# A four-layer network with routed experts and a state scan: scatters paced by steps, expert weights loaded in the attention, whole 128-row blocks in the gated experts, one projection from turned rows

## The chip, the cores and the metric

The program runs on one core of a Trainium2 chip. The metric is the device time of one execution in microseconds (us).

## The reference, cut to what matters

The input is 8 sequences of 256 tokens with 128 numbers each: 2048 tokens, 16 tiles of 128 rows, four chunks of 512. Four layers follow one another, each of the form

```
xn = layernorm(x)
x  = x + attention(xn) + ffn(xn)
```

The layers differ in both parts:

```
layer 0: 16-head attention            | routed light and heavy attention
layer 1: attention with taylor_exp    | 8 experts, top 2, gated:
                                      |   (silu(t @ w1[e]) * (t @ w3[e])) @ w2[e],  176 wide
layer 2: rope attention, 16 heads     | 8 experts, top 2: relu(h @ W1[e]) @ W2[e],  512 wide
layer 3: selective state scan:        | three blocks of quantised linear layers with LoRA
  proj = silu(conv(x)) @ W_x.T        |
  B, C = proj[..., :16], proj[..., 16:32]
  dt   = softplus(proj[..., 32:] * W_dt + b_dt)
  h    = exp(dt * A) * h + (x * dt) * B;  y = h . C
```

In the Taylor attention the exponential of a score s is replaced by a polynomial of second degree, so that the rows of scores need no maximum.

## The kernel before

The kernel is a chain of stages. Each stage is one block of code for every engine, and `signals` (L75 to L82) closes it: SyncE clears the stage's semaphores one after the other and a barrier of all engines follows. So a stage ends with whichever of its engines ends last, and SyncE's loads count as well.

*Normalisation* (`layer_norm_stage`, L107 on) runs once a layer: VectorE takes mean and variance, TensorE turns the normed tiles (L150), ScalarE saves the turned rows to `xnT` (L159). Beside this, SyncE loads the weights of the layer, in the order of a list that the program's end holds for each layer (L2145 for layer 1, L2165 for layer 2), and waits for all of them (L117 is the load's line). Layer 1 has 12 loads there and layer 2 eight; the experts' `up` and `down` are among them. In layer 3 the list holds no experts.

*Gate* (`gate_stage`, from L1369): TensorE multiplies with the router (L1386); VectorE and ScalarE choose two experts for each token and work out, for each token, the two rows of the table `slots` in DRAM into which it goes. `slots` has 39 tiles of 128 rows, each tile for one expert; `tile_expert_int` says which.

*Taylor attention* (`taylor_attention_stage`) has 32 steps, each with scores (L1210), the polynomial, and products with the values (L1233), on two buffers of each kind; other small jobs (projections ahead of a group of heads, the turning of results, output) stand in an order that `taylor_jobs` writes down for every step. `scores_ready` counts the steps whose scores TensorE has made. ScalarE's line L1282 squares the scores of a step, two calls a step, and VectorE's L1318 copies a job's keys, 256 columns, out of PSUM. GpSimd sends the tokens out beside the steps: `send_rows` (L1482) is an indirect DMA that scatters one tile of 128 tokens, with a weight and a number beside each (130 columns), into `slots`; 32 of these are issued in a row, as there are 16 tiles and two experts for each token. SyncE waits for all 32 in `load_first_chunks` (L1486) and then loads the first three chunks of four tiles of `slots` into the ring from which the experts read.

*Experts* (`sparse_experts_stage`, L1495 to L1648) runs once in layer 1 with `gated=True` and once in layer 2 with `gated=False`. It goes through the 39 tiles. For tile i TensorE turns the rows (L1538), reads the tile's expert into a register (`value_load`, L1548) and multiplies with `up` at that register's place (L1552); in the gated form ScalarE takes the SiLU of the first 176 columns (L1590) and VectorE multiplies that with the other 176 (L1629) into `hid`. TensorE turns `hid` (L1560), VectorE saves the turned block to `hid_T` (L1638), and TensorE multiplies with `down` (L1569); ScalarE weights the result (L1600) and GpSimd scatters it (L1607). On TensorE the three parts belong to three tiles: turn of tile i+1, up of i, turn of hidden of i-1, down of i-2. The 176 hidden columns are handled as a block of 128 and one of 48: `widths = (P, L1_H - P)`. So the second transpose makes 48 rows, VectorE copies 128 rows and then 48 rows, and the second down weight load has 48 rows. `FC_SAVES` says that two copies count as one save in the gated form.

*Preparation of the scan* (`ssm_prepare_stage`, L1655 to L1791): TensorE multiplies the normed rows with `w_in` (L1682), VectorE and GpSimd do the convolution, and ScalarE saves it through SiLU as `xs`. TensorE makes `projT` (33 rows: 16 of B, 16 of C, one of dt, 2048 columns; L1698), which ScalarE saves (L1738). Then B is made once more with its columns the other way around, by 32 matmuls with `xs` as the weights (L1703), into the PSUM bank 7, which VectorE copies to `b_cols`; then dt is spread over the 256 channels by 8 matmuls of 512 columns (L1711), in two halves m = 0 and 1 on four banks each; the last one of m = 0 uses bank 7 and waits for the copy. VectorE adds the bias (L1781) and folds (`scalar_tensor_tensor` with -1 and min) for either half; ScalarE takes exponential and logarithm (L1747 among them), and VectorE's last instruction of a half is L1789.

Names in the profile are those of the buffer's first use: `queryT` in the experts stands for `row_T`, `silu` and `hid`, `values` for `hid_T`; `probsT`, `values` and `probs` in the Taylor stage are its own blocks. A matmul of fp32 operands shows as two passes, so the counts of TensorE's rows are twice those of the code.

## Time and profile before

| | |
|---|---|
| median of three runs | 1910.08 us (1907.47 to 1913.40) |
| the profiled execution | 1910.69 us |
| its span | 1908.9 us |
| mean granted TensorE clock (1.00 is 2.4 GHz) | 0.909 |
| busy share: TensorE, VectorE, ScalarE, GpSimd | 83%, 62%, 53%, 19% |

The stretches of the stages from layer 1 on, as the barriers in the trace show them (us from the start of the span), with the granted clock where it matters:

| stage | from | to | us | clock |
|---|---|---|---|---|
| normalisation, layer 1 | 750.99 | 767.59 | 16.60 | 0.50 |
| gate, layer 1 | 767.59 | 787.52 | 19.93 | 0.50 |
| Taylor attention | 787.52 | 1077.15 | 289.63 | 0.98 |
| gated experts | 1077.15 | 1165.47 | 88.32 | 0.89 |
| normalisation, layer 2 | 1165.47 | 1183.26 | 17.79 | |
| gate, layer 2 | 1183.26 | 1203.72 | 20.46 | |
| rope attention | 1203.72 | 1403.0 | 199.28 | |
| experts of layer 2 | 1403.0 | 1513.88 | 110.88 | |
| normalisation, layer 3 | 1513.88 | 1526.03 | 12.15 | |
| preparation of the scan | 1526.03 | 1610.83 | 84.80 | 0.71 |
| scan | 1610.83 | 1820.60 | 209.77 | |
| feed-forward of layer 3 | 1820.60 | 1908.9 | 88.30 | |

The span is what the profiler saw of the engines; the execution's own time is 1.8 us longer. Since a barrier stands between two stages, the shares of the whole span tell little, and each stage is read by itself: which engine or queue ends last in it, and what that one waited for. In the tables of rows, `PEq` or `POOLq` as a releaser is the engine's own instruction queue, and `PEld` is TensorE's loading of weights, which can run beside a matmul.

### The profile page before, as it was taken

Reading aid. Unit: us, or ns where it says so; the run is one execution under the profiler, and the core shown is the slowest. Engines: PE = TensorE matmul, PEld = TensorE weight load, DVE = VectorE, ACT = ScalarE, POOL = GpSimd, SP = SyncE. Lnnn points to the kernel's source line nnn. Section 1 sums busy time; section 2 is a strip of 40 time slices with the busy share of each in tenths; the row PEclk is TensorE's granted clock in tenths of the full one; section 3 lists DMA queues with packets and bytes.
Section 4 is the critical chain, followed back from the end, with each engine's and each line's share of the span. In section 5 each row is a group of like instructions: output and inputs, shape, how many; then the busy total and the mean of one; then the engine's idle time right before and its main releaser. Section 6 shows DMA issues by size and latency. Waiting matters only on the chain. (4 is left out here: it accounts for less than half of the span.)

```text
span 1908.9 us, 32052 instructions
## 1 busy us (share of the span) xinstructions
PE 1586.0 (83%) x10934; PEld 1109.8 (58%) x10934; DVE 1179.1 (62%) x3072; ACT 1003.2 (53%) x2670; POOL 368.9 (19%) x381
## 2 busy tenths in 40 slices
PE   3799999679999996699999892699889454999955
PEld 2577777446666664478777672455557323555533
DVE  5699997557777776445454344666623544778864
ACT  2488887436666665254454341044444243999921
POOL 1000000000000000330000151543214200878800
PEclk9899999869999998699999995799989775999976
DMA  4000000030000002110000024000011201333200
GB/s 132 1 1 2 1 1 1 23 109 1 1 1 1 1 1 90 36 42 1 1 1 1 26 63 153 12 15 13 27 29 51 88 3 20 85 84 84 83 1 22
DMA packets 43789, 62.50 MB, mean 33 GB/s; under 512 B 7384, under 2 KB 29728, under 8 KB 42816
## 3 DMA queue, kind: packets, MB, share of 16 engines
q1 hardware_dynamic: 39088, 51.08, 9.0%
q0 software_dynamic: 4544, 9.38, 1.4%
q8 instruction: 93, 1.52, 0.3%
q14 instruction: 64, 0.52, 0.1%
HBM read 49.88 MB, written 15.75 MB: 34 GB/s over the span
## 5 line engine op out<-in xcount | busy, mean ns | idle before, releaser
L562 ACT ACTIVATE probs<-psum_all,pair_negmax 128x256 f32<-128x256 f32 x512 | 235.8, 473 | 160.5 <-DVE pair_negmax L661 88.6
L1908 POOL TENSOR_TENSOR weighted<-state,c_all 128x512 f32<-128x512 f32 x128 | 160.1, 1275 | 123.8 <-DVE state L1918 99.6
L1918 DVE TENSOR_TENSOR_SCAN state<-decay,psum_all 128x512 f32<-128x512 f32 x128 | 148.9, 1207 | 44.1 <-PE psum_all L1837 44.0
L661 DVE TENSOR_REDUCE pair_negmax<-psum_all 128x2 f32<-128x512 f32 x192 | 123.7, 686 | 66.8 <-PE psum_all L477 66.8
L687 DVE TENSOR_SCALAR probs<-probs,pair_recip 128x256 f32<-128x256 f32 x512 | 146.2, 350 | 4.5
L1607 POOL DMA_INDIRECT found<-values,dest x78 | 74.5, 955 | 377.2 <-ACT values L1600 368.9
L477 PE MATMUL psum_all<-keys,queryT 64*128 64x256 f32 x1024 | 144.1, 400 | 2.5 <-ACT probs L562 2.5
L573 ACT ACTIVATE probsT<-psum_all 128x512 f32<-128x512 f32 x256 | 140.1, 611 | 0.7 <-PE psum_all L488 0.5
L502 PE MATMUL psum_all<-probsT,values 128*64 128x256 f32 x1024 | 138.8, 392 | 0.0
L488 PE MATMUL psum_all<-ident,probs 128*128 128x128 f32 x1024 | 133.1, 273 | 2.8 <-ACT probsT L573 1.9
L488 PEld LDWEIGHTS psum_all<-ident,probs 128*128 128x128 f32 x1024 | 119.1, 141 | 18.1 <-issue 4.4
L477 PEld LDWEIGHTS psum_all<-keys,queryT 64*128 64x128 f32 x1024 | 92.6, 190 | 54.4 <-issue 46.4
L1847 PE MATMUL psum_all<-weighted,ident 128*128 128x512 f32 x256 | 124.2, 610 | 0.0
L1889 ACT ACTIVATE parts<-xdtT,b_cols 128x256 f32<-128x256 f32 x256 | 108.6, 500 | 0.0
L562 ACT ACTIVATION_READ_ACCUMULATOR probs<-psum_all,pair_negmax 128x1 f32 x512 | 103.7, 203 | 0.0
L996 ACT ACTIVATE keys<-psum_all 128x1024 f32<-128x1024 f32 x64 | 62.0, 1021 | 76.5 <-PE psum_all L952 76.5
L1062 DVE TENSOR_REDUCE queryT<-psum_all 128x4 f32<-128x1024 f32 x64 | 77.6, 1221 | 26.8 <-PE psum_all L942 26.8
L1233 PE MATMUL psum_all<-values 128*128 128x65 f32 x768 | 92.7, 270 | 0.0
L1837 PEld LDWEIGHTS psum_all<-ident,parts 128*128 128x128 f32 x512 | 61.4, 147 | 51.7 <-ACT parts L1889 32.6
L1233 PEld LDWEIGHTS psum_all<-values 128*128 128x128 f32 x768 | 90.8, 192 | 0.0
L1895 ACT ACTIVATE decay<-dt,a_neg 128x510 f32<-128x510 f32 x128 | 84.7, 713 | 0.0
L1837 PE MATMUL psum_all<-ident,parts 128*128 128x128 f32 x512 | 72.1, 286 | 14.1 <-ACT parts L1889 12.6
(355 smaller groups left out, 3187.7 us busy)
## 6 DMA issues: line engine op xcount, KB each, us to landing
c_all<-c_rows SPq DMA_DIRECT2D x64, 256.0 KB, 3.3
slots<-slot_fill_dram SPq DMA_DIRECT2D x2, 2535.0 KB, 14.3
ring<-slots SPq DMA_DIRECT2D x18, 260.0 KB, 2.8
keys<-found SPq DMA_DIRECT2D x16, 256.0 KB, 4.5
up<-up_dram SPq DMA_DIRECT2D x1, 2048.0 KB, 9.1
down<-down_dram SPq DMA_DIRECT2D x1, 2048.0 KB, 13.5
up<-up_dram SPq DMA_DIRECT2D x1, 1408.0 KB, 8.7
found<-values,dest POOLq DMA_INDIRECT x78, 2.2
```

Source lines behind the costliest of these rows:

```text
L477: last = nc.tensor.matmul(k.psum[score_bank(u, j)][:, SEQ * t:SEQ * (t + 1)], k.queryT[rows, p, P * t:P * (t + 1)], k.keysT[rows, p, :], s ...
L488: last = nc.tensor.transpose(k.psum[TA + j][:, SEQ * kt + P * t:SEQ * kt + P * (t + 1)], k.probs[:, 2 * (u % PAIR_BUF) + j, t, P * kt:P * ...
L502: last = nc.tensor.matmul(k.psum[OB][HD * j:HD * (j + 1), 0:SEQ], c.value(q, 2 * p + j, kt), k.probsT[:, 2 * (u % PAIR_TBUF) + j, kt, :], ...
L562: nc.scalar.activation(k.probs[:, 2 * (u % PAIR_BUF) + j, t, :], k.psum[score_bank(u, j)][:, SEQ * t:SEQ * (t + 1)], ACT.Exp, bias=k.pair_ ...
L573: nc.scalar.activation(k.probsT[:, 2 * (u % PAIR_TBUF) + j, :, :].rearrange("p a n -> p (a n)"), k.psum[TA + j][:, :], ACT.Copy)\
L661: nc.vector.reduce_max(k.pair_negmax[:, u % 2, SUB * j:SUB * (j + 1)], src, AXX, negate=True).then_inc(s.negmax_ready, 1)
L687: nc.vector.tensor_scalar(piece, piece, k.pair_recip[:, u % 2, i:i + 1], None, ALU.mult).then_inc(s.probs_normed, 1)
L1233: last = nc.tensor.matmul(ob[:, 2 * V1 * t + V1 * j:2 * V1 * t + V1 * (j + 1)], kernel[:, at:at + P], w.values1[:, q % 2, kt, h, :], start ...
L1837: last = nc.tensor.transpose(k.psum[u % PARTS_RING][:, P * j:P * (j + 1)], w.parts[:, r % 2, j, P * m:P * (m + 1)], k.ident[:, :])
L1847: nc.tensor.matmul(k.psum[acc(q, m)][:, :], k.ident[:, :], w.weighted[:, u % RING, :], start=(n == 0), stop=(n == L3_N - 1)).then_inc(s.su ...
L1908: nc.gpsimd.tensor_tensor(w.weighted[:, u % RING, :], w.state[:, u % RING, :], w.c_all[:, u // L3_DC % C_RING, :], ALU.mult)\
L1918: nc.vector.tensor_tensor_scan(w.state[:, u % RING, :], w.decay[:, u % L3_RING, :, :].rearrange("p b n -> p (b n)"), k.psum[u % PARTS_RING ...
```

## The change

Four things are done.

1. `up` and `down` leave the lists of the normalisation in layers 1 and 2. They become `w.expert_loads`, which SyncE issues at the start of `load_first_chunks` in the attention stage, and it waits for them there, ahead of the wait for the scattered rows.
2. In the Taylor attention GpSimd sends four tiles at once; before each of the other 28 scatters it waits for the scores of one more step.
3. In the gated experts the hidden block is padded with zeros to 256 columns, by one memset for which TensorE waits at the stage's start (a new semaphore, `padded`). Both transposes then make 128 rows, VectorE saves both with one copy of 256 columns, and both down weight loads have 128 rows. The buffers of layer 1's experts are made 256 wide for this.
4. In the preparation of the scan the 32 matmuls for B's columns go, with their copy. The dt matmuls follow `projT` directly. Behind them TensorE turns the first 16 rows of `projT`, 128 columns at a time, into bank 4, which the first bias addition has set free, and VectorE copies that to `b_cols` behind its two folds.

```diff
 def taylor_attention_stage(...):
...
                 for t in range(2 * TILES):
+                    if t >= 4:
+                        pool.wait_ge(s.scores_ready, t - 3)
                     send_rows(nc, k, w, s, t)
...
 def load_first_chunks(nc, k, w, sp, s):
 
+    for dst, name in w.expert_loads:
+        nc.sync.dma_start(dst, k.dram[name]).then_inc(s.weights_loaded, 16)
+    sp.wait_ge(s.weights_loaded, 16 * len(w.expert_loads))
     sp.wait_ge(s.rows_sent, 16 * 2 * TILES)
...
 def sparse_experts_stage(nc, k, w, gated):
...
-    widths = (P, L1_H - P) if gated else (P,) * L2_FC
...
+                if gated:
+                    pe.wait_ge(s.padded, 1)
                 turn_row(0)
...
-                            pe.wait_ge(s.hidden_saved, FC_SAVES[gated] * (j - 1))
+                            pe.wait_ge(s.hidden_saved, (j - 1))
                         for f in range(FC):
-                            last = nc.tensor.transpose(k.psum[4 + j % 2][0:widths[f], P * f:P * (f + 1)], w.hid[:, j % 2, P * f:P * f + widths[f]],
+                            last = nc.tensor.transpose(k.psum[4 + j % 2][:, P * f:P * (f + 1)], w.hid[:, j % 2, P * f:P * (f + 1)],
                                                        k.ident[:, :])
...
-                            last = nc.tensor.matmul(k.psum[6 + j % 2][:, 0:P], w.hid_T[0:widths[f], j % 2, P * f:P * (f + 1)],
-                                                    w.down[0:widths[f], bass.ds(experts[j] * (FC * P) + P * f, P)], start=(f == 0), stop=(f == FC - 1))
+                            last = nc.tensor.matmul(k.psum[6 + j % 2][:, 0:P], w.hid_T[:, j % 2, P * f:P * (f + 1)],
+                                                    w.down[:, bass.ds(experts[j] * (FC * P) + P * f, P)], start=(f == 0), stop=(f == FC - 1))
...
+                if gated:
+                    nc.vector.memset(w.hid[:, :, L1_H:2 * P], 0.0).then_inc(s.padded, 1)
...
-                        nc.vector.tensor_tensor(w.hid[:, i % 2, :], w.silu[:, i % 2, :], k.psum[2 + i % 2][:, L1_H:2 * L1_H], ALU.mult)\
+                        nc.vector.tensor_tensor(w.hid[:, i % 2, 0:L1_H], w.silu[:, i % 2, :], k.psum[2 + i % 2][:, L1_H:2 * L1_H], ALU.mult)\
...
-                        if gated:
-                            for f in range(FC):
-                                nc.vector.tensor_copy(w.hid_T[0:widths[f], j % 2, P * f:P * (f + 1)], k.psum[4 + j % 2][0:widths[f], P * f:P * (f + 1)])\
-                                    .then_inc(s.hidden_saved, 1)
-                        else:
-                            nc.vector.tensor_copy(w.hid_T[:, j % 2, :], k.psum[4 + j % 2][:, :]).then_inc(s.hidden_saved, 1)
+                        nc.vector.tensor_copy(w.hid_T[:, j % 2, 0:FC * P], k.psum[4 + j % 2][:, 0:FC * P]).then_inc(s.hidden_saved, 1)
...
 def ssm_prepare_stage(...):
...
-                for t in range(TILES):
-                    for m in range(L3_DC):
-                        last = nc.tensor.matmul(k.psum[7][:, L3_N * t:L3_N * (t + 1)], w.xs[:, m, P * t:P * (t + 1)], w.w_x[:, m, 0:L3_N],
-                                                start=(m == 0), stop=(m == L3_DC - 1))
-                last.then_inc(s.b_made, 1)
                 pe.wait_ge(s.proj_saved, CHUNKS)
                 for m in range(L3_DC):
                     for g in range(CHUNKS):
-                        if m == 0 and g == CHUNKS - 1:
-                            pe.wait_ge(s.b_saved, 1)
                         last = nc.tensor.matmul(k.psum[4 * (1 - m) + g][:, :], w.w_dt[:, m, :], w.projT[:, CHUNK * g:CHUNK * (g + 1)], start=True, stop=True)
                     last.then_inc(s.dt_made, 1)
+                pe.wait_ge(s.dt_biased, 1)
+                for t in range(TILES):
+                    last = nc.tensor.transpose(k.psum[4][:, L3_N * t:L3_N * (t + 1)], w.projT[0:L3_N, P * t:P * (t + 1)], k.ident[0:L3_N, 0:L3_N])
+                last.then_inc(s.b_made, 1)
...
-                dve.wait_ge(s.b_made, 1)
-                nc.vector.tensor_copy(w.b_cols[:, :, :].rearrange("p t n -> p (t n)"), k.psum[7][:, 0:L3_N * TILES]).then_inc(s.b_saved, 1)
                 for m in range(L3_DC):
...
+                dve.wait_ge(s.b_made, 1)
+                nc.vector.tensor_copy(w.b_cols[:, :, :].rearrange("p t n -> p (t n)"), k.psum[4][:, 0:L3_N * TILES])
...
-        use_experts_buffers(k, w, L1_H)
+        use_experts_buffers(k, w, 2 * P)
+        w.expert_loads = ((w.up[:, :], "up1"), (w.down[:, :], "down1"))
...
-            (w.w_out[:, :, :], "w_out1"), (w.router[:, :], "router1"), (w.up[:, :], "up1"), (w.down[:, :], "down1"),
-            (w.causal[:, :], "causal"), (k.counting[:, :], "counting"), (k.routing[:, :], "routing"))]
+            (w.w_out[:, :, :], "w_out1"), (w.router[:, :], "router1"), (w.causal[:, :], "causal"), (k.counting[:, :], "counting"), (k.routing[:, :], "routing"))]
```

The queue of SyncE in layer 1, from the end of the normalisation's loads to the first chunks of the ring, was this before (a branch at the end of a block shows the last wait of that block; the barriers' own rows are left out):

```order
L117 DMA w_out<-w_out_dram 128x1024
L117 DMA router<-router_dram 128x8
L117 DMA up<-up_dram 128x2816
L117 DMA down<-down_dram 128x2048
L117 DMA causal<-causal_dram 128x384
L117 DMA counting<-counting_dram 128x256
L117 DMA routing<-routing_dram 128x215
L110 UNCONDITIONAL_BRANCH [waits weights_loaded]
...
L1490 DMA ring<-slots 128x4x130 [waits rows_sent]
L1490 DMA ring<-slots 128x4x130 x2
```

and is this now (the lines of the changed program are numbered a little differently):

```order
L116 DMA w_out<-w_out_dram 128x1024
L116 DMA router<-router_dram 128x8
L116 DMA causal<-causal_dram 128x384
L116 DMA counting<-counting_dram 128x256
L116 DMA routing<-routing_dram 128x215
L109 UNCONDITIONAL_BRANCH [waits weights_loaded]
...
L1490 DMA up<-up_dram 128x2816
L1490 DMA down<-down_dram 128x2048
L1494 DMA ring<-slots 128x4x130 [waits rows_sent,weights_loaded]
L1494 DMA ring<-slots 128x4x130 x2
```

The two loads moved past the two barriers that enclose the gate, and the first chunk of the ring now waits for them as well as for the scattered rows.

VectorE in the gated experts, for the first tiles (`queryT` is `hid`, `values` is `hid_T`), before:

```order
L1629 TENSOR_TENSOR queryT<-queryT,psum_all 128x176 x2
L1638 COPY values<-psum_all 128x128
L1638 COPY values<-psum_all 48x128
L1629 TENSOR_TENSOR queryT<-queryT,psum_all 128x176
L1638 COPY values<-psum_all 128x128
L1638 COPY values<-psum_all 48x128
```

and now, with the stage's first instruction, the memset:

```order
L1628 MEMSET queryT 128x2x80
L1621 TENSOR_TENSOR queryT<-tile_expert,ring 128x4
L1624 SCALAR_TENSOR_TENSOR dest<-queryT,ring 128x4
L1636 TENSOR_TENSOR queryT<-queryT,psum_all 128x176 x2
L1643 COPY values<-psum_all 128x256
L1636 TENSOR_TENSOR queryT<-queryT,psum_all 128x176
```

The two copies of each tile became one, and nothing else of VectorE's order in the loop moved.

TensorE in the preparation of the scan, before:

```order
L1682 MATMUL psum_all<-xnT,w_in 128x512 x16
L1687 MATMUL psum_all<-lora_a,lora_b 128x128 x6
L1692 MATMUL psum_all<-ident,linear 128x128 x6
L1698 MATMUL psum_all<-xs,w_x 33x512 x8
L1703 MATMUL psum_all<-w_x,xs 128x16 x32
L1711 MATMUL psum_all<-projT,w_dt 128x512 x8
```

and now:

```order
L1684 MATMUL psum_all<-xnT,w_in 128x512 x16
L1689 MATMUL psum_all<-lora_a,lora_b 128x128 x6
L1694 MATMUL psum_all<-ident,linear 128x128 x6
L1700 MATMUL psum_all<-xs,w_x 33x512 x8
L1706 MATMUL psum_all<-projT,w_dt 128x512 x8
L1710 MATMUL psum_all<-ident,projT 128x16 x16
```

The 32 matmuls ahead of the dt matmuls are gone, and 16 transposes stand behind them.

## Rows read from the trace of the kernel before

**Rows 1.** Timeline 750 to 768: start, us, engine, line, operation, tiles, [idle before, releaser].

```profile
756.57 0.54 SPq L117 DMA_DIRECT2D routing<-routing_dram  x1
...
761.61 0.60 ACT L159 ACTIVATE xnT<-psum_all 128x512 f32<-128x512 f32 x1 [0.43 <-PE psum_all L150]
...
767.62 0.56 PE L1386 MATMUL psum_all<-router,xnT 128*128 128x8 f32 x2 [6.06 <-PEq L82]
```

**Rows 2.** DMA issues of the same stretch: tiles, queue, count, KB each, us to landing.

```profile
w_out<-w_out_dram SPq DMA_DIRECT2D x1, 512.0 KB, 5.3
...
routing<-routing_dram SPq DMA_DIRECT2D x1, 107.5 KB, 9.9
```

**Rows 3.** Timeline 1165 to 1184, normalisation of layer 2.

```profile
1176.08 0.60 ACT L159 ACTIVATE xnT<-psum_all 128x512 f32<-128x512 f32 x1 [0.43 <-PE psum_all L150]
...
1183.30 0.99 PE L1386 MATMUL psum_all<-router,xnT 128*128 128x8 f32 x4 [7.26 <-PEq L82]
```

**Rows 4.** Timeline 1513 to 1527, normalisation of layer 3.

```profile
1524.50 0.60 ACT L159 ACTIVATE xnT<-psum_all 128x512 f32<-128x512 f32 x1 [0.43 <-PE psum_all L150]
1526.03 0.15 POOL L1671 MEMSET padded<- 128x48 f32 x1 [27.51 <-POOLq L82]
```

**Rows 5.** Line L1590, 1078 to 1143: count, ns least/median/most, first and last start.

```profile
L1590 ACT ACTIVATE queryT<-psum_all x38: 317/318/318, 1079.8 to 1142.7; 128x176 f32<-128x176 f32 x38
```

**Rows 6.** Timeline 1122 to 1127, two tiles of the gated experts.

```profile
1122.67 0.47 DVE L1638 COPY values<-psum_all 128x128 f32<-128x128 f32 x2
...
1124.65 0.32 PEld L1552 LDWEIGHTS psum_all<-up,queryT 128*128 128x128 f32 x2
...
1126.17 0.47 DVE L1638 COPY values<-psum_all 128x128 f32<-128x128 f32 x2
```

**Rows 7.** Groups by form, 1092 to 1143: busy, mean ns of one, idle before, releaser.

```profile
L1569 PEld LDWEIGHTS psum_all<-down,values 48*128 48x128 f32 x58 | 8.5, 184 | 3.5
...
L1538 PEld LDWEIGHTS psum_all<-ident,ring 128*128 128x128 f32 x30 | 4.2, 139 | 3.6
L1560 PEld LDWEIGHTS psum_all<-ident,queryT 128*48 128x48 f32 x30 | 3.1, 103 | 4.7 <-issue 4.7
```

**Rows 8.** Timeline 1570 to 1600, preparation of the scan.

```profile
1570.99 9.33 PE L1703 MATMUL psum_all<-w_x,xs 128*128 128x16 f32 x64
...
1571.10 0.59 ACT L1738 ACTIVATE projT<-psum_all 33x512 f32<-33x512 f32 x1 [1.12 <-PE psum_all L1698]
...
1580.16 10.12 PE L1711 MATMUL psum_all<-projT,w_dt 128*128 128x512 f32 x16
...
1586.88 2.35 DVE L1781 TENSOR_SCALAR dt<-psum_all,b_dt 128x2048 f32<-128x2048 f32 x1 [6.10 <-PE psum_all L1711]
...
1599.92 2.29 DVE L1789 SCALAR_TENSOR_TENSOR dt<-dt,xdt 128x2048 f32<-128x2048 f32 x1 [3.68 <-ACT xdt L1747]
```

**Rows 9.** Line L1482, 780 to 840: the scatters of layer 1, columns as in rows 5.

```profile
L1482 POOL DMA_INDIRECT slots<-probs,slot x32: 954/958/1508, 790.3 to 831.3; - x32
```

**Rows 10.** Timeline of ScalarE in the Taylor attention: one operation of four steps.

```profile
819.90 1.51 ACT L1282 ACTIVATE values<-psum_all 128x768 f32<-128x768 f32 x2 [0.89 <-PE psum_all L1210]
...
827.92 1.51 ACT L1282 ACTIVATE values<-psum_all 128x768 f32<-128x768 f32 x2 [0.89 <-PE psum_all L1210]
...
854.33 1.51 ACT L1282 ACTIVATE values<-psum_all 128x768 f32<-128x768 f32 x2 [0.89 <-PE psum_all L1210]
...
862.35 1.51 ACT L1282 ACTIVATE values<-psum_all 128x768 f32<-128x768 f32 x2 [0.89 <-PE psum_all L1210]
```

**Rows 11.** Line L1318 in the Taylor attention, columns as in rows 5.

```profile
L1318 DVE COPY probsT<-psum_all x16: 414/415/416, 790.4 to 1031.6; 128x256 f32<-128x256 f32 x16
```

**Rows 12.** Line L1548, TensorE's queue, 1092 to 1143, columns as in rows 5.

```profile
L1548 PEldq TENSOR_LOAD <-tile_expert_int x30: 298/407/490, 1092.5 to 1142.3; - x30
```

**Rows 13.** Windows: stretch, its length, PE, PEld, DVE, ACT, POOL, clock, DMA, GB/s.

```profile
1565.70:1576.00 10.30, 10.30 (x58) 6.23 (x56) 0.00 (x0) 3.88 (x6) 0.00 (x0) 1.00 0.10 13
1576.00:1586.20 10.20, 10.20 (x28) 6.66 (x28) 0.42 (x1) 0.00 (x0) 0.00 (x0) 0.50 0.00 0
```

14 lines of the change are left out of this document (7 added, 7 removed).

## The prediction

> **What bounds the kernel now.** The program is one chain of stages with a barrier between each two, so I read the timeline at the stage boundaries first, then in each stage that the diff touches the wait that ends last.
>
> In the normalisation of layer 1 the compute is done when ScalarE's last copy ends at 761.61 + 0.60 = 762.2 us; TensorE's next matmul, behind the barrier, starts at 767.6 [rows 1]. In between only the queue of SyncE is open: its twelfth load, routing, is issued at 756.57 [rows 1] and lands 9.9 us later, at 766.5 [rows 2], 1.1 us ahead of the matmul. Loads ahead of the big ones land sooner (w_out after 5.3 us, [rows 2]). Layer 2 shows the same gap: copy over at 1176.08 + 0.60 = 1176.7, next matmul at 1183.3 [rows 3]. Layer 3 loads no experts, and there the next stage starts at 1526.03, 0.9 us behind the last copy's end (1524.50 + 0.60 = 1525.1) [rows 4]: that is the barrier alone.
>
> In the gated experts the time is a loop over two tiles, not one engine. 38 Silu calls start between 1079.8 and 1142.7: 62.9 / 37 = 1.70 us a tile [rows 5]. VectorE's two copies of a tile end at 1122.67 + 0.47 = 1123.14; TensorE's queue, which waited for them ahead of its down matmuls, then goes through registers and the expert's number, and the weight load of the next up matmul starts at 1124.65; matmul, Silu and product follow, and the copies end again at 1126.17 + 0.47 = 1126.64 [rows 6]. That is 1.51 + 1.99 = 3.50 us for two tiles. The array has gaps of its own: the 58 weight loads of 48 rows have 3.5 us of idle time before them and the 30 row transposes behind them 3.6 us [rows 7], (3.5 + 3.6) / 30 = 0.24 us a tile, so that both limits lie near 1.7.
>
> In the preparation of the scan, 64 matmul passes for B (9.33 us from 1570.99) stand between the last copy of projT (1571.10 + 0.59 = 1571.7) and the 16 passes for dt (from 1580.16); VectorE starts on the first half of dt at 1586.88 [rows 8]. From there VectorE and ScalarE alternate up to the barrier.
>
> **The change, part by part.** Times are sums against the profiled execution's 1910.69 us, which lies 0.6 us above the median of the runs shown (1910.08) and inside their spread.
>
> 1. *Weights moved into the attention (both layers with experts).* SyncE's two last-landing transfers leave the normalisation. What stays lands under the compute: in layer 1 seven loads up to 758.6 or soon after, and three small ones which now follow at once; in layer 2 six that are smaller still. So each stage should end as layer 3's does: 762.2 + 0.9 = 763.1 instead of 767.6, a gain of 4.5 us, and 1176.7 + 0.9 = 1177.6 instead of 1183.3, a gain of 5.7 us. Together **-10.2 us**. The two transfers are issued at the attention's start, where SyncE has nothing else to do; the ring's first chunks, queued behind the new wait, need all scattered rows anyway. If the cover were gone, a layer would pay back its 4.5 or 5.7 us. Ends: 0 and -10.2.
>
> 2. *Scatters paced.* Four go at once, the others one per step; the 28 waits stand on GpSimd, which has nothing else behind them. Where all 32 scatters run at once (790.3 to 831.3 us, 958 ns each, [rows 9]) the step from 819.90 to 827.92 takes 8.02 us; the like step without any, 854.33 to 862.35, takes 8.02 us as well [rows 10]. There is nothing to win: **0 us**. The last scatter waits for the scores of step 28 of 32, four steps of 6 to 8 us before the end, more than its landing and the three ring loads need. Ends: 0, and the price of the slow rival below.
>
> 3. *Gated experts in whole blocks.* All loads now have 128 rows, so the array's 0.24 us a tile should go. But the loop of two tiles stays. It loses what two copies in one instruction save: 0.47 becomes 0.415, a 128x256 copy [rows 11], so 0.06; and, by an estimate, half of the 3.6 / 30 = 0.12 us that each row transpose waits [rows 7], as the up matmul stands right behind it, 0.06. Two tiles at the mean, 3.41 - 0.12 = 3.29 us, are 1.64 a tile. The queue's share holds a read of the expert's number of 298 to 490 ns, median 407 [rows 12]; at its shortest the loop is 3.18, 1.59 a tile. I take 1.61 in 39 tiles: 39 x 0.09 = 3.5, less 0.25 for the new memset that TensorE waits for first. **-3.3 us**. Ends: 0 if the queue alone sets the pace, 39 x 0.24 = 9.4 if the array does.
>
> By the Trainium skill ("TensorE: Matmul & The Clock Gate", on LDWEIGHTS), a weight load takes time by its columns and the row count does not matter. The lengths agree with that: 184 ns with 48 rows; 103 ns for 48 columns and 139 for 128 [rows 7]. The idle time before the 48-row loads does not: 3.5 us in 58. By the rule alone the change removes nothing and adds (139 - 103) x 39 = 1.4 us of loading.
>
> 4. *B's columns from turned rows.* The 32 matmuls (64 passes) go; the dt passes can start when projT is saved, 1571.7 + 0.15. The clock granted is 1.00 up to 1576.0 and 0.50 from there to 1586.2 [rows 13]. The 16 dt passes took 10.12 us, 6.04 of them at half clock and 4.08 at full: (6.04 / 2 + 4.08) / 16 = 0.44 us a pass at full clock. Eight of them end 8 x 0.44 + 0.2 later, at 1575.6; VectorE starts there instead of at 1586.88: **-11.3 us**. At half clock (0.89 us a pass) the second half of dt ends at 1571.85 + 16 x 0.89 = 1586.1, where VectorE now takes it up after the first half's sum (2.35 us) and fold (about the 2.29 us of a product of that shape), 4.6 us after 1586.88, at 1591.5 [rows 8]: -5.4. I take full clock, as the array had it from 1565.7 and long passes take the place of the short ones that stood ahead of the fall. The 16 new transposes come behind the dt passes and the copy (0.415 us, as in [rows 11]) behind the folds, where VectorE has 3.68 us idle for ScalarE's logarithm [rows 8]: hidden. Ends: -5.4 and -11.3.
>
> Sum: -10.2 + 0 - 3.3 - 11.3 = -24.8; 1910.7 - 24.8 = **1885.9 us**. Later stages only start earlier. Where the granted clock changes depends on the moment, so 3 us either way are open.
>
> **Rivals.**
> - *The array, not the loop, sets the gated tiles.* For it: its gaps come before every 48-row load. Against: the copies' end and the next up load follow each other in the same pattern in each tile. Then part 3 gives 9.4 - 0.25: 1880.0 us.
> - *The 48-row gaps are free and the queue sets the pace.* By the rule of the skill above there is nothing to win either. Then part 3 gives between 0 and +1.7: 1889.2 to 1890.9 us.
> - *dt at half clock*: part 4 gives -5.4: 1891.8 us. Against it: the array works without a pause now.
> - *Slower: scatters hold up steps.* GpSimd and VectorE block each other, the burst hid in the idle first steps, and paced scatters hit 28 full ones. Price: 28 x (0.96 busy + 0.30 to the next) = 35 us; 1885.9 + 35 = 1921 us. It decides the sign once a scatter costs a step over 0.9 us. Against: the step of 8.02 us with scatters is as full as the one without [rows 10]. The Trainium skill ("Advanced Engine Details and Errata", on GPSIMD) has the two engines share a read and a write interface, in conflict with VectorE instructions that read two SBUF inputs; this trace shows no such cost beside the scatters.
> - *The moved loads gate what they left*: instruction code or the small loads arrive late, and part 1 gives half: 1891 us.
>
> **How the numbers follow.** Forecast 0.56; array 0.12; no gain in part 3 0.13; half clock 0.10; part 1 halved 0.05; slow scatters 0.02; no difference, the freed time turning up as waits elsewhere, 0.02. The likeliest is 1885.9 us, its own range 1882 to 1890. The whole range, 1878 to 1892, takes in all but the slow cases and sums of several. About 0.3% (5.7 us) is what a measurement here can tell from no change. Faster by more: 0.96; within: 0.02; slower: 0.02.
>
> **What would show it.** In the changed profile: the gate's first matmul 1 us behind ScalarE's last copy in layers 1 and 2, the two weight loads issued at the attention's start; attention steps of 8.02 and 7.23 us as before with single scatters beside them; no idle time before the down weight loads and 1.55 to 1.65 us between Silu calls; VectorE's first dt instruction 4 us behind projT's last copy, at a granted clock of 1.00. A normalisation that still waits for a load, Silu calls at 1.70 or below 1.5, or dt at 0.50 would each show its step wrong.

## The result and the profile after

The changed kernel takes **1879.91 us** in the median of 9 runs (1877.78 to 1892.62; the longest lies outside the range of the forecast), the kernel before 1913.40 in the median of 10 runs beside it (1907.47 to 1916.92): a ratio of 0.9834, 95% interval 0.9814 to 0.9854. The forecast was 1885.9 with a range of 1878 to 1892. The profiled execution took 1880.36 us (span 1878.6, granted clock 0.913) where that of before took 1910.69.

Between the barriers of the two traces, one profiled execution of each kernel, the time went like this. The last column is the change of the time that the stage spends with the granted clock at 0.50.

| stage | before | after | change | of it at half clock |
|---|---|---|---|---|
| layer 0, five stages | 750.98 | 749.71 | -1.27 | +14.0 |
| normalisation, layer 1 | 16.59 | 12.14 | -4.45 | -4.5 |
| Taylor attention | 289.62 | 291.34 | +1.72 | +4.2 |
| gated experts | 88.33 | 83.92 | -4.41 | -3.5 |
| normalisation, layer 2 | 17.79 | 12.14 | -5.65 | -5.7 |
| rope attention | 199.30 | 198.03 | -1.27 | -1.3 |
| experts of layer 2 | 110.86 | 111.83 | +0.97 | +1.0 |
| preparation of the scan | 84.80 | 73.02 | -11.78 | -11.1 |
| scan | 209.99 | 210.58 | +0.59 | +0.9 |
| feed-forward, with the last barrier | 88.07 | 83.49 | -4.58 | -11.7 |

(The two gates and the last normalisation differ by 0.2 us in all. In layer 0, which no edit touches, most of the added half-clock time lies where it costs nothing: the second stage takes 36.18 us with 4.5 of it and 36.07 with 15.6.) The four stages that the prediction names give -4.45 - 5.65 - 4.41 - 11.78 = -26.3 us; it had -10.2 - 3.3 - 11.3 = -24.8. The other -4 us are the feed-forward, which no edit touches, less small differences. The Taylor attention's +1.72 us are mostly the 1.25 us of its third step, for which see the second experiment.

Normalisation, in the timeline of the changed kernel (start, duration, engine, line):

```profile
760.34 0.60 ACT L158 ACTIVATE xnT<-psum_all 128x512 f32<-128x512 f32 x1 [0.43 <-PE psum_all L149]
...
761.90 6.97 PE L1387 MATMUL psum_all<-router,xnT 128*128 128x8 f32 x32 [1.61 <-PEq L81]
...
1167.68 0.60 ACT L158 ACTIVATE xnT<-psum_all 128x512 f32<-128x512 f32 x1 [0.43 <-PE psum_all L149]
...
1169.25 2.06 PE L1387 MATMUL psum_all<-router,xnT 128*128 128x8 f32 x9 [1.61 <-PEq L81]
```

and the two loads in the attention that follows the gate:

```profile
up<-up_dram SPq DMA_DIRECT2D x1, 1408.0 KB, 5.9
down<-down_dram SPq DMA_DIRECT2D x1, 1024.0 KB, 8.5
```

The gate's first matmul now stands 0.96 us behind ScalarE's last copy (761.90 against 760.34 + 0.60), where it stood 5.4 behind it [rows 1], and in layer 2 0.97, where it was 6.6 [rows 3]. The loads land 5.9 and 8.5 us after their issue, at the head of a stage in which SyncE then waits for the scatters for 240 us.

The gated experts, SiLU calls and the weight loads by their forms (1086 to 1137 us), with the up loads of the kernel before (1092 to 1143 us) last:

```profile
L1595 ACT ACTIVATE queryT<-psum_all x39: 317/317/318, 1075.6 to 1136.2; 128x176 f32<-128x176 f32 x39
```

```profile
L1574 PEld LDWEIGHTS psum_all<-down,values 128*128 128x128 f32 x127 | 16.7, 192 | 0.0
...
L1557 PEld LDWEIGHTS psum_all<-up,queryT 128*128 128x128 f32 x62 | 9.2, 188 | 7.2 <-issue 7.0
L1565 PEld LDWEIGHTS psum_all<-ident,queryT 128*128 128x128 f32 x63 | 8.9, 141 | 8.4 <-issue 4.8 <-DVE queryT L1636 0.3
...
L1541 PEld LDWEIGHTS psum_all<-ident,ring 128*128 128x128 f32 x30 | 4.3, 143 | 0.0
```

```profile
L1552 PEld LDWEIGHTS psum_all<-up,queryT 128*128 128x128 f32 x60 | 10.3, 211 | 0.0
```

From the first of 39 calls to the last are 60.6 us, 1.595 a tile where it was 1.70 [rows 5]. The idle time before the down loads and before the row transposes is gone (0.0, against 3.5 and 3.6 in [rows 7]). What is new is 7.2 us before the up loads, which waited for nothing before; the loads for the hidden transposes have 8.4 us, about as they had.

The preparation of the scan:

```profile
1556.22 0.59 ACT L1737 ACTIVATE projT<-psum_all 33x512 f32<-33x512 f32 x1 [1.13 <-PE psum_all L1700]
...
1556.86 7.13 PE L1706 MATMUL psum_all<-projT,w_dt 128*128 128x512 f32 x16 [0.68 <-ACT projT L1737]
...
1560.60 2.35 DVE L1778 TENSOR_SCALAR dt<-psum_all,b_dt 128x2048 f32<-128x2048 f32 x1 [15.73 <-PE psum_all L1706]
...
1563.93 1.16 PE L1710 MATMUL psum_all<-ident,projT 16*128 16x16 f32 x16
...
1569.79 0.42 DVE L1783 COPY b_cols<-psum_all 128x256 f32<-128x256 f32 x1
...
1573.64 2.29 DVE L1788 SCALAR_TENSOR_TENSOR dt<-dt,xdt 128x2048 f32<-128x2048 f32 x1 [3.35 <-ACT xdt L1746]
```

and the window around the dt matmuls (columns as in [rows 13]):

```profile
1550.50:1567.60 17.10, 13.90 (x46) 5.26 (x44) 6.93 (x4) 5.78 (x7) 0.00 (x0) 1.00 0.06 8
```

VectorE's first dt instruction starts 3.8 us behind projT's last copy (1560.60 against 1556.22 + 0.59), where it was 15.2 [rows 8], and the granted clock is 1.00 through the dt matmuls. B's copy waits for nothing, and VectorE has 3.35 us left before the logarithm is ready.

### The profile page after: what moved, and what is told of

Same layout as the page of the kernel before. It is cut to its first block and busy times, and to the rows that moved or that the text cites. A ratio compares the mean times of both kernels' runs of the same rounds, so it can differ in the third digit from the quotient of the medians.

```text
span 1878.6 us, 31923 instructions
## 1 busy us (share of the span) xinstructions
PE 1564.5 (83%) x10886; PEld 1096.3 (58%) x10886; DVE 1176.6 (63%) x3034; ACT 999.2 (53%) x2670; POOL 368.0 (20%) x381
## 5 line engine op out<-in xcount | busy, mean ns | idle before, releaser
L1061 DVE TENSOR_REDUCE queryT<-psum_all 128x4 f32<-128x1024 f32 x64 | 77.6, 1221 | 24.7 <-PE psum_all L941 24.7
```

## The experiments

Their times are compared with runs of the kernel before on the same chip; where a stage's length decides, it is read between the barriers of the trace, as in the table above.

**One edit at a time.** Each of four kernels is the kernel before with one part of the change.

*The weights alone*:

```diff
+    for dst, name in w.expert_loads:
+        nc.sync.dma_start(dst, k.dram[name]).then_inc(s.weights_loaded, 16)
+    sp.wait_ge(s.weights_loaded, 16 * len(w.expert_loads))
     sp.wait_ge(s.rows_sent, 16 * 2 * TILES)
```

> Only the experts' weights are moved into the attention; the rest is as before. Theory: SyncE's queue alone ended the two normalisations, so they go from 16.59 and 17.79 us to 12.14 each, 10.1 us in all, and nothing else pays for it: 1900.6 us where before has 1910.7. Rival: the transfers at the attention's start hold up what stands there, and the Taylor stage (289.6 us) or the rope attention (199.3 us) is longer by over 1 us. On the feed-forward, 88.1 us before and 83.5 in the changed kernel, which no edit touches: if the clock's moments make the difference, its length here goes with its time at half clock (59.8 us before, 48.1 after), wherever between 83 and 89 us that lies; if one of the edits makes it, it is 83.5 in that edit's run alone.

Measured: normalisations of 12.15 and 12.05 us, 10.2 us less than in the kernel before; Taylor attention 288.55, rope attention 198.97, so the attention pays nothing. The gain depends on what it is counted from: in the next three kernels, which leave the loads where they were, the two normalisations take 16.20 to 16.66 and 16.66 to 17.15 us, so that the edit is worth 8.7 to 10.2 us. The ratio is 0.9949 (0.9928 to 0.9969), 9.8 us of 1913. In the profiled execution the preparation of the scan (87.62 us where before has 84.80) and the feed-forward (93.96, with 70.1 us at half clock, where before has 88.07) are longer, though neither was touched. The feed-forward lies outside the 83 to 89 us that were expected, though its half-clock time is as long as it is.

*The pacing alone*:

```diff
                 for t in range(2 * TILES):
+                    if t >= 4:
+                        pool.wait_ge(s.scores_ready, t - 3)
                     send_rows(nc, k, w, s, t)
```

> Only the scatters are paced. Theory: no step is longer or shorter for it, 8.02, 7.23, 7.43 and 11.75 us as before, and the whole is within 0.3% of before. The third step (7.16 us before, 8.41 in the changed kernel) is set by the clock alone: it is 8.41 where the granted clock falls to 0.50 beside it and 7.16 where it stays at 1.00. Rival: a scatter that meets a full step costs it, and the third step is 8.4 here at a granted clock of 1.00; with 28 such scatters the Taylor stage would be longer by 1 us or more.

Measured: ratio 1.0003 (0.9982 to 1.0024), Taylor attention 288.51 us. ScalarE's squares, one pair a step, which mark the third step and the fourth, in this kernel and then in the changed one:

```profile
805.15 1.51 ACT L1284 ACTIVATE values<-psum_all 128x768 f32<-128x768 f32 x2 [3.35 <-PE psum_all L1212]
...
812.31 1.51 ACT L1284 ACTIVATE values<-psum_all 128x768 f32<-128x768 f32 x2 [1.10 <-PE psum_all L1212]
...
819.74 1.51 ACT L1284 ACTIVATE values<-psum_all 128x768 f32<-128x768 f32 x2 [0.89 <-PE psum_all L1212]
```

```profile
800.04 1.51 ACT L1283 ACTIVATE values<-psum_all 128x768 f32<-128x768 f32 x2 [3.47 <-PE psum_all L1211]
...
808.45 1.51 ACT L1283 ACTIVATE values<-psum_all 128x768 f32<-128x768 f32 x2 [1.10 <-PE psum_all L1211]
...
815.88 1.51 ACT L1283 ACTIVATE values<-psum_all 128x768 f32<-128x768 f32 x2 [0.89 <-PE psum_all L1211]
```

The third step is 812.31 - 805.15 = 7.16 us here and 808.45 - 800.04 = 8.41 in the changed kernel; the next one takes 7.43 in both. The windows of that step in the two kernels, and in the kernel before (in order: this one, changed, before; the granted clock is the third number from the end):

```profile
805.15:812.31 7.16, 7.12 (x61) 5.25 (x62) 4.41 (x11) 3.86 (x7) 1.12 (x1) 1.00 0.04 12
```

```profile
800.04:808.45 8.41, 8.41 (x61) 6.30 (x62) 4.29 (x11) 3.97 (x8) 1.02 (x1) 0.82 0.03 10
```

```profile
805.32:812.48 7.16, 7.12 (x61) 5.25 (x62) 4.40 (x11) 3.86 (x8) 5.63 (x6) 1.00 0.15 49
```

The granted clock is 1.00 in this one and 0.82 in the changed kernel. The kernel with the whole blocks alone, which does not pace, has a third step of 8.11 us at a granted clock of 0.85. So the 1.25 us go with the clock and not with the scatters. Six scatters in the step of before (5.63 us of GpSimd) left it at 7.16 as well: a scatter costs a step nothing, and the pacing gains nothing either.

*The whole blocks alone*:

```diff
-                        if gated:
-                            for f in range(FC):
-                                nc.vector.tensor_copy(w.hid_T[0:widths[f], j % 2, ...
+                        nc.vector.tensor_copy(w.hid_T[:, j % 2, 0:FC * P], ...
```

> Only the gated experts' blocks are made whole. Theory: the loop of two tiles gets shorter, SiLU calls come every 1.59 to 1.62 us where they came every 1.70, and the experts' stage of layer 1 goes from 88.3 to 84 to 85 us: 3.5 to 4.4 us less in the whole. Rival, the array's gaps alone: 1.46 a tile and 79 us for the stage. Rival, nothing but the clock made the stage shorter: 1.70 a tile in the stretch at full clock.

Measured: SiLU calls from 1079.6 to 1140.2 us, 60.6 / 38 = 1.595 a tile, as in the changed kernel; the stage 84.73 us. The whole came to 0.9981 of before (0.9961 to 1.0002), 3.6 us, which is not clear of no difference: for this edit the stage and the tile speak, not the whole.

*B's columns alone*:

```diff
-                for t in range(TILES):
-                    for m in range(L3_DC):
-                        last = nc.tensor.matmul(k.psum[7][:, L3_N * t:L3_N * (t + 1)], w.xs[...
...
+                for t in range(TILES):
+                    last = nc.tensor.transpose(k.psum[4][:, L3_N * t:L3_N * (t + 1)], w.projT[...
```

> Only B's columns come from turned rows. Theory: the preparation goes from 84.8 us to 73 where the clock stays at 1.00 through the dt matmuls, and to 79 where it falls to 0.50 before them; VectorE's first dt instruction stands 4 us behind the last copy of projT in the one case and 7 to 8 in the other. Total 1899 (1898 to 1905). Rival: the changed kernel's 11.8 us hang on the other edits' shift of the moment, and here the preparation stays above 79.

Measured: preparation 73.05 us, ratio 0.9929 (0.9904 to 0.9954), 13.6 us. The other edits are not needed for it; 11.75 us of the profiled execution's gain lie in this stage and 4.6 in the feed-forward, which took 83.50 us. It did so in this one of the four kernels alone, which by the expectation of the first would make this edit its cause; the part on the feed-forward comes back to that.

**What in the whole blocks pays.** Two kernels take one half of that edit back from the changed kernel.

```diff
-                            last = nc.tensor.matmul(..., w.hid_T[:, j % 2, P * f:P * (f + 1)], w.down[:, ...
+                            last = nc.tensor.matmul(..., w.hid_T[0:widths[f], j % 2, P * f:P * (f + 1)], w.down[0:widths[f], ...
```

> The changed kernel, but the second down matmul's weight load has 48 rows again; transposes and the one copy stay whole. Theory (loop of two tiles, of which the one copy gave 0.055 us and the array's vanished gaps the rest of 0.21): SiLU calls every 1.66 to 1.68 us at full clock where the changed kernel has 1.595, idle time before the 48-row loads again. Rival, the array's gap adds to each tile in full: 1.70 or more. Rival, the copy alone made the difference: 1.60.

```diff
-                        nc.vector.tensor_copy(w.hid_T[:, j % 2, 0:FC * P], k.psum[4 + j % 2][:, 0:FC * P]).then_inc(s.hidden_saved, 1)
+                        for f in range(FC):
+                            nc.vector.tensor_copy(w.hid_T[:, j % 2, P * f:P * (f + 1)], k.psum[4 + j % 2][:, P * f:P * (f + 1)])...
```

> The changed kernel, but VectorE saves the turned hidden block with two copies of 128x128 again. Theory: 0.055 us more in the loop of two tiles, 1.62 us a tile at full clock where the changed kernel has 1.595. Rival, the copies' end paces the tiles and the array's gaps gave nothing: back to 1.70. Rival, the array alone: 1.595.

Each of these two ran once (1886.89 and 1885.62 us), and the tile is what they are read for. Measured, in the kernel with the 48-row load, the SiLU calls as a group, two of them in the timeline, and weight loads by form:

```profile
L1596 ACT ACTIVATE queryT<-psum_all x39: 317/318/318, 1075.0 to 1139.1; 128x176 f32<-128x176 f32 x39
```

```profile
1108.34 0.32 ACT L1596 ACTIVATE queryT<-psum_all 128x176 f32<-128x176 f32 x1 [0.32 <-PE psum_all L1558]
...
1110.05 0.32 ACT L1596 ACTIVATE queryT<-psum_all 128x176 f32<-128x176 f32 x1 [0.32 <-PE psum_all L1558]
```

```profile
L1575 PEld LDWEIGHTS psum_all<-down,values 48*128 48x128 f32 x50 | 7.4, 184 | 3.0
...
L1542 PEld LDWEIGHTS psum_all<-ident,ring 128*128 128x128 f32 x26 | 3.6, 139 | 3.1
```

and the SiLU calls of the kernel with two copies:

```profile
L1596 ACT ACTIVATE queryT<-psum_all x39: 317/317/318, 1075.8 to 1137.2; 128x176 f32<-128x176 f32 x39
```

With 48 rows in that one load a tile takes 64.1 / 38 = 1.69 us again, in steady running 1.71 (1108.34, 1110.05), as in the kernel before, although transposes and copy stay whole, and the idle time of 3.0 and 3.1 us before the 48-row loads and the row transposes is back. With two copies it takes 61.4 / 38 = 1.616. So of 0.105 us a tile the load's rows carry nearly all, and the copy some 0.02. The theory had 1.66 to 1.68 for the first; the rival with the array's gap in full fits better. For the second it had 1.62, and that came.

Why the kernel before runs at 1.71 shows in one stretch of 30 us at full clock, 1100 to 1130 us (busy time of PE first, with its passes in brackets): before, with 48 rows in the load, and changed.

```profile
1100.00:1130.00 30.00, 30.00 (x159) 21.18 (x158) 13.99 (x62) 14.74 (x53) 17.01 (x18) 1.00 0.25 72
```

```profile
1100.00:1130.00 30.00, 30.00 (x159) 21.22 (x159) 13.28 (x46) 14.91 (x54) 17.19 (x18) 1.00 0.20 63
```

```profile
1100.00:1130.00 30.00, 29.69 (x168) 20.98 (x167) 13.22 (x45) 13.92 (x55) 17.33 (x19) 1.00 0.21 67
```

Before and with 48 rows TensorE has no idle time at all, at 159 passes; changed, it has 0.31 us and 168 passes. A tile has nine passes: one for the turned rows, two of up, one for each hidden transpose, four of down. Busy time alone does not tell whether the array was held up by itself, so here are the passes of down, of the next turned rows and of the next up, with 48 rows and then changed (the line for down gives all four passes the shape of the first):

```profile
1110.07 0.80 PE L1575 MATMUL psum_all<-down,values 128*128 x4
...
1110.80 0.33 PE L1542 MATMUL psum_all<-ident,ring 128*128 128x128 f32 x1
...
1110.97 0.76 PE L1558 MATMUL psum_all<-up,queryT 128*128 x2
```

```profile
1110.29 0.61 PE L1574 MATMUL psum_all<-down,values 128*128 x4
...
1110.73 0.27 PE L1541 MATMUL psum_all<-ident,ring 128*128 128x128 f32 x1
...
1111.01 0.85 PE L1557 MATMUL psum_all<-up,queryT 128*128 x2
```

From the first pass of down to the turned rows it is 0.73 us with a 48-row load among them and 0.44 with whole ones; from the turned rows to up it is 0.17 and 0.28. In the starts of single passes, from 1100 to 1130 us, the mean distances within down and to the turned rows are 0.112, 0.205, 0.213 and 0.202 us with the 48-row load, before as well, and 0.112 each with whole ones. In both kernels with 48 rows the up pass stands 0.164 to 0.169 us behind the turned rows in every tile, so it waits for nothing that varies, and a tile's nine distances add up to 1.71 or 1.72. In the changed kernel that distance is 0.21 to 0.35 us: the up load waits there for TensorE's queue. So the array was the bound before, with pauses around the 48-row loads that stand inside its busy time, and now the loop is.

The Trainium skill ("Perfetto Trace Analysis", on identifying the most contended engine) has it that matmul busy time is no good measure of the distance to the peak, and takes the arithmetic done and the busy share of the weight loads instead. The trace agrees on the first: 30.00 us busy in a kernel that did 5% fewer passes in them. The passes, which stand for the arithmetic, show the difference; the weight loads, 21.18 and 20.98 us, hardly do.

**Is it now the loop?** The changed kernel, with the expert's number read behind the up matmul:

```diff
                                          start=True, stop=True).then_inc(s.up_made, 1)
+                        if i + 1 < N:
+                            experts[i + 1] = read_expert(i + 1)
```

> The changed kernel, and TensorE reads the next tile's expert right behind the up matmul, while it would wait for the hidden block, and no longer ahead of the next up matmul; in both experts' stages. Theory: the read of 0.30 to 0.41 us leaves the loop of two tiles, so a gated tile takes 1.40 to 1.45 us where it took 1.595, the stage 77 to 79 us where it took 83.9; in layer 2 the loop has the same read, and its stage (111.8 us) gets shorter by up to 39 x 0.15 = 5.9 us, or by nothing if the array sets the pace there. Rival: the array sets the pace at 1.595, or the read is hidden in the queue, and neither stage changes by 1 us.

Measured, SiLU calls as a group and singly, and the loads for the hidden transposes:

```profile
L1599 ACT ACTIVATE queryT<-psum_all x39: 317/318/318, 1077.5 to 1134.3; 128x176 f32<-128x176 f32 x39
```

```profile
1086.14 0.32 ACT L1599 ACTIVATE queryT<-psum_all 128x176 f32<-128x176 f32 x1 [0.26 <-PE psum_all L1559]
...
1087.51 0.32 ACT L1599 ACTIVATE queryT<-psum_all 128x176 f32<-128x176 f32 x1 [0.26 <-PE psum_all L1559]
```

```profile
L1569 PEld LDWEIGHTS psum_all<-ident,queryT 128*128 128x128 f32 x52 | 5.2, 140 | 10.8 <-issue 10.8
```

A gated tile takes 56.8 / 38 = 1.494 us, 0.10 less than in the changed kernel; some of the first come 1.37 us apart (1086.14, 1087.51), later ones 1.50. So the read was in the loop. By the starts of its passes 1.37 us is what whole blocks take when none of the nine waits; the prediction's rival had 9.4 / 39 = 0.24 us a tile from the array, which would be 1.46. The gain is less than expected, since the read now holds up the next thing in TensorE's queue: the loads for the hidden transposes have 10.8 us of idle time before them, and in the trace they start just behind the read's last register operation. The stage took 81.28 us where it took 83.92; in layer 2 nothing came of it (112.52 and 111.83). Even so the whole kernel takes 1889.64 us in the median, 10 more than the changed one: in its trace preparation (75.06) and feed-forward (91.97) ran more at half clock.

**Place or work, in the preparation.** The 32 matmuls of before, behind dt:

```diff
-                    last = nc.tensor.transpose(k.psum[4][:, L3_N * t:L3_N * (t + 1)], w.projT[...], k.ident[...])
+                    for m in range(L3_DC):
+                        last = nc.tensor.matmul(k.psum[4][:, L3_N * t:L3_N * (t + 1)], w.xs[...], w.w_x[:, m, 0:L3_N], ...
```

> The changed kernel, but B's columns are made by the 32 matmuls of before, put where the 16 transposes stand, behind the dt matmuls. Theory: the gain of this edit comes from the place and not from the cheaper work: 64 passes of 0.145 us end 9.3 us behind the dt matmuls, about when VectorE gets to its copy, and the preparation stays within 1 us of the changed kernel's 73.0. Rival: the work itself counts, and the preparation is longer by 4 us or more. The feed-forward's length is again open between 77.7 and 88.2 us and goes with its time at half clock, 44.4 to 65.3 us.

Measured, in the timeline of the preparation:

```profile
1560.87 2.35 DVE L1780 TENSOR_SCALAR dt<-psum_all,b_dt 128x2048 f32<-128x2048 f32 x1 [15.79 <-PE psum_all L1706]
...
1564.10 10.18 PE L1711 MATMUL psum_all<-w_x,xs 128*128 128x16 f32 x64
...
1574.32 0.42 DVE L1785 COPY b_cols<-psum_all 128x256 f32<-128x256 f32 x1 [4.18 <-PE psum_all L1711]
...
1574.74 2.28 DVE L1790 SCALAR_TENSOR_TENSOR dt<-dt,xdt 128x2048 f32<-128x2048 f32 x1
```

The matmuls take 10.18 us, where they took 9.33 ahead of dt [rows 8], but behind dt they run beside VectorE's and ScalarE's work; the copy waits for them until 1574.32, and the preparation takes 73.90 us, 0.9 more than with transposes. So 10.9 of the 11.8 us come from the place. (The whole, 1884.88 us, is 5 above the changed kernel; its feed-forward took 88.11 us.)

**The feed-forward.** No edit touches it, and it took between 83.5 and 94.1 us. These are its windows (stretch, length, busy PE, PEld, DVE, ACT, POOL, granted clock, and so on) in six kernels: changed, before, the weights alone, B's columns alone, blocks alone, and the one with the early read.

```profile
1795.06:1878.55 83.49, 43.31 (x184) 28.32 (x184) 46.63 (x178) 17.67 (x21) 0.00 (x0) 0.71 0.05 13
```

```profile
1820.81:1908.88 88.07, 48.42 (x184) 31.49 (x184) 46.86 (x178) 17.68 (x21) 0.00 (x0) 0.66 0.04 12
```

```profile
1811.73:1905.69 93.96, 54.34 (x184) 35.29 (x184) 46.92 (x178) 17.67 (x21) 0.00 (x0) 0.63 0.04 12
```

```profile
1810.82:1894.32 83.50, 43.30 (x184) 28.31 (x184) 46.66 (x178) 17.67 (x21) 0.00 (x0) 0.71 0.04 13
```

```profile
1816.85:1910.91 94.06, 54.48 (x184) 35.42 (x184) 46.89 (x178) 17.67 (x21) 0.00 (x0) 0.63 0.04 12
```

```profile
1795.99:1887.96 91.97, 52.33 (x184) 33.29 (x184) 46.89 (x178) 17.68 (x21) 0.00 (x0) 0.64 0.04 12
```

VectorE and ScalarE work the same 46.6 to 46.9 and 17.7 us in all, TensorE the same 184 passes; TensorE's busy time and the length go with the clock granted, 0.71 at 83.5 us and 0.63 at 94. In all twelve kernels with this code unchanged, length and half-clock time go together: 83.49 us with 48.1, 84.55 with 50.4, 88.07 with 59.8, 91.97 with 66.5, 93.96 with 70.1. That is (93.96 - 83.49) / (70.1 - 48.1) = 0.48 us for each us at half clock, and all twelve lie within 1 us of that line. One us at half clock is half a us of work lost to an engine that has no pause, so most of this time is on the path. By it the 11.7 us less at half clock make 5.6 us; the stage lost 4.58. No edit makes the difference: B's columns alone have 83.50 as the changed kernel has, but three other kernels that hold this edit as well have 91.97 (the early read), 92.1 (two copies) and 84.55 (48 rows).

What does go with the length is where the clock's changes fall against the stage's start. The traces record every change of the granted clock. In the three kernels with the weights, the pacing and the blocks alone it last fell 3.0 to 3.1 us ahead of the stage, and they took 93.96 to 94.06 us; in the changed kernel and the one with B's columns alone 5.6 us ahead, 83.49 and 83.50; with the early read and with two copies 5.1 to 5.2 us ahead, 91.97 and 92.10; in the kernel before and the one with the 32 matmuls behind dt it fell 0.9 to 1.0 us after the start, 88.07 and 88.11. With 48 rows it fell 4.5 us ahead, 84.55. Kernels with different edits agree to 0.13 us where the clock falls alike, and half a us in that moment can make 8 us, not in one direction. Two more experiments tried to force it.

*Filling TensorE's pause* with products that nobody reads, four or six a block:

```diff
                         last.then_inc(s.first_made, 1)
+                    for _ in range(4):
+                        nc.tensor.matmul(k.psum[4][:, :], k.ident[:, :], k.xnT[:, 0:CHUNK], start=True, stop=True)
```

> The changed kernel, and in the feed-forward TensorE makes four products of 512 columns that nobody reads (identity and a chunk of xnT into a bank that is free there) behind the first matmuls of each of its three blocks, where it has 7.3 us without work. Theory: the feed-forward's 77.7 to 88.2 us in kernels that don't touch it are the clock's doing; with these products the granted clock falls less, the half-clock time of 44 to 65 us drops, and the stage gets shorter at about 0.45 us per us: 70 us if half of the 44 us go, 58 if all go. Rival: the length comes from something else, and the stage stays at 77 us or more, plus what the products hold up (3.4 us of them at full clock, 6.9 at half, both under 7.3: nothing).

> As with four products, but six of them in each block: 5.2 us at full clock, 10.3 at half, which is 3 us more than TensorE's pause. Theory: the clock stays at 1.00 in more of the stage than with four, 58 to 65 us; where it is at 0.50 all the same, the products cost up to 3 us a block. Rival: as there.

Measured: with four the half-clock time falls from 48.1 to 38.7 us, but the stage takes 84.71 us, so the products cost what the clock gives back; the whole is 1879.47. With six it takes 91.2 us with 55.8 at half clock, the whole 1887.38. The theory's 58 to 70 us did not come; as a remedy this failed. By the line above, 38.7 us at half clock would make 79 us, so the four products cost 5.7 us by themselves.

*Moving its start* by semaphores that SyncE clears ahead of it, in the changed kernel (17) and in that with the early read (7):

```diff
-    with signals(nc, ..., "out_made", "x_added") as s:
+    with signals(nc, ..., "out_made", "x_added", *[f"idle_{n}" for n in range(17)]) as s:
```

> The changed kernel, and the scan's stage ends with 17 more semaphores that SyncE clears, at 55 ns each: the feed-forward starts 0.9 us later and does the same work. Theory: its length hangs on the moment at which it meets the changes of the granted clock, and nothing else in it differs between kernels; begun 0.9 us later it falls in with the runs that took 88.2 us (65 us of it at half clock) instead of 77.7 (44), and the whole takes 0.9 + 10.5 us more, 1891.8 us. Rival: the edits themselves made the feed-forward short, and it stays at 83.5 us with its last barrier, 1881.3 in all.

> The kernel with the early read of the expert, and 7 more semaphores cleared at the scan's end, so that the feed-forward starts 0.4 us later. Theory: there it took 86.2 us without its last barrier; begun 0.4 us later it falls in with the changed kernel's 77.7, and the whole drops by 8.1 us, from 1889.6 to 1881.5, though an instruction's work was added and none removed. Rival: it stays at 86.2 and the whole is 0.4 us longer.

Measured, in this order:

```profile
1792.94:1880.82 87.88, 48.20 (x184) 31.26 (x184) 46.80 (x178) 17.67 (x21) 0.00 (x0) 0.68 0.04 12
```

```profile
1792.34:1880.38 88.04, 48.39 (x184) 31.43 (x184) 46.83 (x178) 17.67 (x21) 0.00 (x0) 0.66 0.04 12
```

With a scan's stage longer by 0.8 us (211.36 instead of 210.58), the feed-forward of the changed kernel takes 87.88 us instead of 83.49; longer by 0.5 us, that of the other takes 88.03 instead of 91.97. Both moved the way that was expected, each by about half of it: 4.4 of 10.5 us up, 3.9 of 8.5 down. The starts are not the only thing that differs, as earlier stages came out otherwise too (the first starts its feed-forward at 1792.94 us, ahead of the changed kernel's 1795.06); counted from the last fall of the clock, they moved from 5.6 to 6.2 us and from 5.2 to 6.0, and both stages then take 88 us. And each is one profiled execution: that the moment decides is borne out by the agreement of the kernels above more than by these two. Whole medians are 1884.11 (1879.94 to 1887.19) and 1879.79 us (1878.00 to 1882.18); the second gains 2 us in the preparation as well (73.00 instead of 75.06). It comes out level with the changed kernel's 1879.91, so no version here beats that one by more than can be told.

## Why the prediction was right, and where it was not

*Weights moved*, -10.2: right in mechanism and size. Alone they gave 10.2 us between the barriers, in the changed kernel 10.10, and the attention paid nothing. Counted from other kernels with the old loads it would be 8.7 us at least.

*Scatters paced*, 0: right. Steps with and without scatters agree to 0.01 us; the slow rival's 35 us did not come. The Trainium skill ("Advanced Engine Details and Errata", on GPSIMD) has the two engines share a read and a write interface, with a conflict where VectorE reads two SBUF inputs. No run here shows that: VectorE's L1333, which reads two, takes 0.95 us beside the scatters and 0.95 behind them, and the third step takes 7.16 us with six scatters in it and 7.16 with one.

*Gated experts*, -3.3: the sum was nearly right, 1.595 us a tile against 1.61 and -4.41 for the stage, but the working behind it was wrong. The step that failed is "the time is a loop over two tiles, not one engine" for the kernel before. There the array was the bound: its nine distances add up to 1.71 us a tile, and one 48-row load brings that back. The loop of two tiles becomes the bound only when the load's pauses go, and it stands at 1.595. So the terms were misplaced: the copy's 0.06 us and half of the transposes' wait were counted for 0.12 of two tiles, and the copy is worth 0.04 of two tiles while the load's rows are worth 2 x 0.09. That 1.61 came out so near is in part luck: it was set between 1.64 and 1.59 by the length of one read. The rival "the array, not the loop" was right on the bound before and wrong on the time, since it left out the loop that comes next: by the idle time 0.24 us a tile of pauses went, by the starts 0.34 (1.71 less 1.37), and 0.105 was to be had.

By the rule of the Trainium skill ("TensorE: Matmul & The Clock Gate", on LDWEIGHTS) the row count of a load does not matter. For a load's own length the trace agrees (184 ns with 48 rows in [rows 7], 192 with 128 after); for the time of the tile it does not: 1.69 us with one 48-row load, 1.595 with whole ones. What in the array makes the pause around a load with fewer rows was not found.

*B's columns*, -11.3: right, 11.78 in the changed kernel and 11.75 alone. The clock stayed at 1.00 through dt, which decided between -11.3 and -5.4. It did so in all ten kernels whose dt matmuls follow projT at once, and from VectorE's first dt instruction to the barrier these took 23.9 us, as the kernel before did (24.7 with the 32 matmuls behind dt). The early read and the 48 rows have longer preparations (75.06 and 76.58 us), but their surplus lies ahead of dt, with more half-clock time there. The words that B's turning is hidden hold too, and the old matmuls would have been hidden there but for 0.9 us.

*Later stages only start earlier; 3 us either way are open*: this step failed, and the allowance was too small. The feed-forward alone moved by -4.58 us, and between kernels by over 10. That is the term that puts the result 6 us below the forecast: 1.5 us are the named stages, and the rest is the feed-forward less small differences. That it fell to the short side was luck, as no part of the prediction said so. The traces show that its length goes with the moment at which the clock falls against its start, with the work the same; what sets that moment in a given kernel is open.

## What to carry to other kernels

Put a load at the first place where its queue is idle and its reader far, and check a stage's end against every queue that the barrier waits for, not only the computing engines. Where two limits lie close together, a change that removes one is worth only the distance to the other: look for the stretch in which an engine has no idle time at all before calling a loop the bound. And where a serial stage runs at two clock levels, look at its half-clock time before crediting an edit with a difference of some us in a stage that it does not touch; compare stages between their barriers, not whole times.

## What had not been expected of the hardware

A weight load of 48 rows among loads of 128 makes the array pause around it: the two passes on it and the first pass behind them start 0.205, 0.213 and 0.202 us after the one ahead where whole blocks have 0.112, though the load itself is not longer. The idle time before the loads, 3.0 / 50 = 0.06 and 3.1 / 26 = 0.12 us, shows only part of that. And the same feed-forward took from 83.5 to 94.1 us by the clock granted, 0.71 to 0.63, and a last fall of the clock 5.1 or 5.2 us ahead of its start instead of 5.6 went with 8 us more.
